# Heads of an attention layer: two or three unread products behind each lead fill, in place of one

**Profile.** The page is one execution under the profiler, slowest core; times in us unless marked ns, Lnnn a source line. Parts: engine busy times, 40 slices in busy tenths (PEclk is TensorE's granted clock), DMA queues, the critical chain, the costliest instruction groups (busy, mean ns, idle before and its releaser), DMA issues. The chain is left out here.

```text
span 1102.7 us, 23124 instructions
## 1 busy us (share of the span) xinstructions
PE 923.1 (84%) x8499; PEld 686.4 (62%) x8499; DVE 814.1 (74%) x1760; ACT 637.2 (58%) x1455; POOL 492.1 (45%) x666
## 2 busy tenths in 40 slices
PE   3026999999569999999999999999984599999930
PEld 1025888888357755666566656656573499888820
DVE  3895565655589877999999999999358656556657
ACT  1662444443367626888888888888848344444400
POOL 2725777775356521223232232323310377777620
PEclk9557999999689987999999999999997599999965
DMA  8824565554638672446466464553258433333258
GB/s 302 303 83 120 191 223 214 204 199 152 210 121 279 198 220 65 97 113 145 106 141 120 112 143 98 115 122 81 68 168 324 135 103 101 106 102 104 93 196 294
DMA packets 101550, 172.81 MB, mean 157 GB/s; under 512 B 17664, under 2 KB 65408, under 8 KB 101440
## 3 DMA queue, kind: packets, MB, share of 16 engines
q1 hardware_dynamic: 87808, 134.09, 41.8%
q0 software_dynamic: 13632, 37.24, 10.3%
HBM read 101.55 MB, written 69.47 MB: 155 GB/s over the span
## 5 line engine op out<-in xcount | busy, mean ns | idle before, releaser
L1968 ACT ACTIVATE spare<-h_psS 128x512 f32<-128x512 f32 x576 | 308.9, 598 | 60.2 <-PE h_psS L1853 51.9
L1996 DVE TENSOR_REDUCE h_part<-h_psM 128x2 f32<-128x1024 f32 (+3 forms) x256 | 252.8, 1019 | 16.2 <-PE h_psM L1828 7.7
L2027 POOL TENSOR_SCALAR_AFFINE_SELECT spare<-spare 128x256 f32<-128x256 f32 x256 | 99.5, 407 | 273.9 <-ACT spare L1968 273.9
L903 PE MATMUL m_psG<-wgu,m_x_hi 128*128 x568 | 191.9, 419 | 1.7 <-DVE m_x_lo L976 1.0
L1853 PE MATMUL h_psS<-h_QT,h_KT 49*128 49x512 f32 x720 | 177.8, 388 | 0.4 <-DMA h_QT<-h_row 0.3
L1884 PE MATMUL h_psO<-spare,a_VP 128*17 128x256 f32 (+3 forms) x3072 | 169.0, 330 | 0.5 <-POOL spare L2027 0.4
L863 POOL DMA_INDIRECT ys<-m_y,m_slot_u x142 | 140.1, 987 | 58.3 <-issue 36.5
L1828 PE MATMUL h_psM<-h_KT,h_QT 48*128 48x128 f32 (+1 forms) x720 | 158.7, 388 | 0.0
L857 POOL DMA_INDIRECT m_xg<-xn,m_slot_u x138 | 133.4, 967 | 47.3 <-issue 38.1
L965 ACT ACTIVATE m_act_g<-m_psG 128x256 f32<-128x256 f32 x142 | 54.8, 386 | 140.6 <-PE m_psG L903 140.6
L1853 PEld LDWEIGHTS h_psS<-h_QT,h_KT 49*128 49x128 f32 x720 | 92.0, 186 | 49.6 <-ACT spare L1968 27.4
(11 more groups left out here) (256 smaller groups left out, 1513.4 us busy)
## 6 DMA issues: line engine op xcount, KB each, us to landing
xn<-spare SPq DMA_DIRECT2D x16, 512.0 KB, 4.4
wg_d<-wgu SPq DMA_DIRECT2D x16, 512.0 KB
results<-ys SPq DMA_DIRECT2D x16, 512.0 KB, 5.6
a_KD<-spare SPq DMA_DIRECT2D x32, 256.0 KB, 3.2
a_OD<-spare SPq DMA_DIRECT2D x128, 64.0 KB, 2.5
wgu<-wg_d SPq DMA_DIRECT2D x16, 512.0 KB, 10.6
last<-ys SPq DMA_DIRECT2D x16, 512.0 KB
h_KT<-a_KD SPq DMA_DIRECT2D x60, 132.0 KB
```

Of the source, the lines that this page charges most:

```text
L903: m = pe.matmul(out, s[:, c, :], ww[c], start=(n == 0), stop=(n == 3 * CC - 1))
L1968: act.activation(prob[k % NP][:, h, :], psS[x % NS][:, :], ACT.Exp).then_inc(s_read, 1)
L1996: m = dve.tensor_reduce(out, psM[k % NM][:, :, at:at + n], AX.X, ALU.max, negate=True)
L2027: m = pool.affine_select(block, block, [[0, 2], [1, P]], ALU.is_ge, 0.0, 0, -1)
```

**Starting point.**

- time, median of 3 runs: 1103.77 us (1102.64 to 1105.8)
- the profiled execution's own time: 1104.38 us
- its span in the profile: 1102.7 us
- TensorE busy: 923.1 us, 84%
- VectorE busy: 814.1 us, 74%
- ScalarE busy: 637.2 us, 58%
- GpSimd busy: 492.1 us, 45%
- mean granted TensorE clock: 0.905
- unread products in the lead: 15, from 397.4 to 416.1 us

**Task.**

```python
q = jnp.concatenate([q_c, _apply_rope(q_e, cos, sin)], axis=-1)
k = jnp.concatenate([k_c, _apply_rope(k_e, cos, sin)], axis=-1)
scores = jnp.einsum('bhqd,bhkd->bhqk', q, k) * scale          # b 4, h 16, q and k 1024, d 16
scores = jnp.where(causal[None, None], scores, -jnp.inf)
att = jax.nn.softmax(scores, axis=-1)
y = jnp.einsum('bhqk,bhkd->bhqd', att, v)
```

**Patch.** Each of the lead's fifteen fills has three unread products of 128x512 behind it, and two where one of the fill's pieces takes mask products, in place of one. By the table FILLS, steps 0, 1, 2, 7 and 8 of a pair have masks, so in the lead (steps 0 to 8, then 0 to 5 of the next pair) eight fills get two and seven get three: 37 unread products in place of 15.

```diff
     FILLS = (((0, 0, 128), (2, 0, 384)), ((1, 0, 256), (5, 512, 256)), ((3, 0, 512),), ((4, 0, 512),), ((5, 0, 512),),
              ((6, 0, 512),), ((7, 0, 512),), ((4, 512, 128), (6, 512, 384)), ((7, 512, 512),))
...
+    def masked(self, i):
+
+        return any(first + n == (qt + 1) * P for qt, first, n in self.FILLS[i])
+
...
                 for k in range(PER + 1):
                     most(k, 0, 1)
-                    unread(1)
+                    unread(2 if order.masked(k % PER) else 3)
                 across(0, psS[NS - 1]).then_inc(row_turned, 1)
                 for k in range(PER + 1, L):
                     most(k, 0, 1)
-                    unread(1)
+                    unread(2 if order.masked(k % PER) else 3)
                 pe.wait_ge(cleared, 1)
                 pe.wait_ge(row_done, 1)
```

**Outcome.** New time over old: 0.9924, so faster.

With two or three unread products behind each lead fill the kernel takes 1095.44 us (median of five, 1093.4 to 1097.98); the kernel before took 1105.8 us beside it (median of five, 1102.64 to 1108.04). The ratio is estimated at 0.9924, with a 95% interval of 0.99 to 0.9948: 0.8% faster, about 8.4 us, and clear of the noise (the two medians alone lie 10.4 us apart). The profiled execution took 1096.47 us, with a span of 1094.8 us against 1102.7 us.

What follows compares the result with a forecast made beforehand. VectorE's reductions pace the lead at TensorE's whole clock, but TensorE at half speed has no slack there, and it fills the heads. Lead -1.3 and heads -2.6 to -3.5 us were summed to -4.5: 1099.3 us, range 1095 to 1108.

Steps and rivals of the forecast that it cites:

- The mechanism: Lead and heads: 22 added unread products keep TensorE busy, its clock stays whole, and both stretches shorten, 4.5 us in all.
- the sum: Lead's -1.3 us plus heads' -2.6 to -3.5 us, reaching the kernel's end: put at -4.5 us.
- The clock holds if TensorE is kept busy in the lead: Lead: clock expected to hold, since 800 to 820 us held 1.00 with 18.46 of 20.00 us busy.
- The added products cost next to nothing at the whole clock: Lead: an unmasked fill keeps TensorE about 1.17 us, level with the reduction's 1.15, so products fill idle time.
- The lead's gain: Lead's second part: shrinks from 14.2 us towards VectorE's 12.5 to 12.7 plus waits, about 12.9: -1.3 us.
- The heads' gain: 416.6 to 430.0 us: eleven reductions took 13.4 us, need 9.9 or 10.8 at the settled pace: -2.6 to -3.5 us.
- The strongest way to slower: Lead: clock falls at the same point regardless; 17 added products cost 0.46 us each, +7.8 us: 1111.6 us; chance of slower 0.18.

**Why the prediction was right, and where its sum was short.**

The mechanism held: TensorE kept its clock, and the lead and the heads both became shorter. The size did not: a gain of 4.5 us was forecast and about 8.4 us measured, and 1095.44 us lies only 0.4 us above the lower end of the forecast range, 1095 to 1108 us. The step that failed is the sum: both of its terms were too small, the lead's (1.3 us, measured 2.3) and the heads' (2.6 to 3.5 us, measured 4.3), and about 1.3 us between the spans was in neither.

The main cause is TensorE's clock. In the kernel before it was granted 0.50 of its speed (1.2 of 2.4 GHz) from 402.6 to 430 us, half of that in the lead and half in the heads; with the change it was granted 1.00 throughout both, and the stretch from the first fill to the last exponential went from 401.5 to 394.9 us, 6.6 of the 7.9 us between the two profiled spans. Four variants show that it is the clock and not the products as such. With fifteen products added as two behind every fill the clock stayed whole and the kernel took 1094.62 us; with as many added behind the last ten fills alone it was low for 10 us in the heads and the kernel took 1100.89 us. Without any unread product it was low for 41 us, and that stretch took 404.7 us; that execution took 1103.52 us, while the kernel's median, 1100.12 us, lies below the 1103.4 us of the kernel before. The one gain on it that the traces show is the lead, 17.5 against 19.8 us. All executions, traced or not, say the same of the clock: its mean was 0.899 to 0.911 in 29 executions of the kernel before, and 0.917 to 0.923 in the thirteen with at least two products behind each fill, with no overlap. With products added behind some of the fills only it was 0.908 to 0.922.

**The clock holds if TensorE is kept busy in the lead: right.** The prediction read that TensorE, busy 3.91 of the first 5.00 us, then fell to half speed, and that a later stretch held the whole clock at 18.46 of 20.00 us busy. With the change the lead is 17.39 of 17.40 us busy at 1.00; with two products behind every fill it is 16.41 of 17.10 us busy, also at 1.00. With products added behind the first five fills alone the clock fell behind the fills that had one each, at 411.4 us. The Trainium skill, in "TensorE: Matmul & The Clock Gate", section "A second HAM failure mode: psum-queue depth-cycling", describes a kernel in which "the PE micro-idles between MM groups frequently enough that HAM oscillates" (HAM is its name for what gates the clock). The trace of the kernel before agrees so far as the fall goes: TensorE was idle 0.18 to 0.31 us before each of the four fills ahead of the fall that waited for VectorE to read a buffer.

**The added products cost next to nothing at the whole clock: right.** The estimate was 1.17 us of TensorE per unmasked fill beside 1.15 us of VectorE. Measured: fills 1.18 us apart, reductions of 1.16 us. With two products in place of three behind the unmasked fills TensorE's lead took 17.1 in place of 17.5 us, so the seven third products cost it about 0.4 us between them; VectorE ended its last lead reduction 18.3 us after the first fill in both, and the third products bring nothing that these runs show.

**The lead's gain, put at 1.3 us: measured 2.3 us.** The sum let the lead's second part shrink from 14.2 us to VectorE's 12.5 to 12.7 us of work there and a wait or two, 12.9 us; it took 11.9 us. From 5.58 us after the first fill to the end of VectorE's last lead reduction, the same reductions before and then after (busy time of PE, PEld, DVE, ACT and POOL, then PEclk; the count after takes in the start of the next reduction):

```profile
402.40:417.39 14.99, 14.95 (x62) 6.09 (x63) 13.45 (x15) 1.55 (x2) 0.00 (x0) 0.51 0.56 138
```

```profile
401.85:414.58 12.73, 12.72 (x79) 5.00 (x78) 12.70 (x16) 1.87 (x3) 0.00 (x0) 1.00 0.52 141
```

VectorE's 1.5 us of waiting went, as forecast, and no wait was left. But its work, taken as fixed, shrank too, from 13.45 to 12.70 us: the lead's last three reductions took 3.76 us where they followed TensorE at half speed and 3.48 us back to back. What the unread products of before cost at half speed shows in the kernel without any: its lead took 17.5 us as well, low clock and all. So one product behind each fill was the worst of these choices for the lead: too few to hold the clock, and at half speed enough to make TensorE the slower engine.

**The heads' gain, put at 2.6 to 3.5 us: measured 4.3 us.** It was sized by the eleven reductions of a stretch of 13.4 us that ended where the clock came back. The first of the eleven belongs to the lead, and the stretch ends 1.2 us before the next reduction can start. The eleventh of the heads' own reductions starts, before and then after, at

```profile
431.16 2.36 DVE L1996 TENSOR_REDUCE h_part<-h_psM 128x2 f32<-128x1024 f32 x2 [0.87 <-PE h_psM L1828]
```

```profile
423.80 2.36 DVE L2000 TENSOR_REDUCE h_part<-h_psM 128x2 f32<-128x1024 f32 x2 [0.43 <-PE h_psM L1832]
```

That is 14.57 and 10.07 us after the first scores product, 4.5 us apart. The first sixteen exponentials, which took 14.40 and take 10.10 us, agree. From the first scores product to the last exponential it is 381.8 against 377.5 us. Both terms together were put at 4.5 us and came to 6.6 us.

**The rest, some 1.3 us between the spans, was not forecast and is not explained.** It lies ahead of the first fill (0.55 us) and behind the last exponential (0.7 us). Over the six traces the first fill started between 394.6 and 397.6 us and the part behind took 300.3 to 304.3 us, without relation to the change, so it is within what the stages around the stretch vary.

**The strongest way to slower, the clock falling anyway and 0.46 us for each product, did not occur in the changed kernel.** It assumed that the fall is fixed by what stands before it. With the first five fills as in the kernel before and products added only behind the others, the profiled execution held 1.00 through the whole lead. Why it held there and not in the kernel before, with the same work up to that point, is open; four of that kernel's ten executions took 1105.69 to 1105.93 us and may have had the fall in the lead, but have no trace. The price of an added product at half speed is not shown by itself: unmasked fills with one product stood 1.26 us apart at half speed in the kernel before, three products of 512 columns in all, which gives an estimate of 0.42 us each, beside the 0.46 us that was assumed. How few products would hold the clock is open too.

**What to carry to other kernels.**

Where TensorE waits for a slower engine in short gaps ahead of a stage that it bounds, read the granted clock of the stage behind: part of the cost of the gaps is paid there (4.3 of 6.6 us here). Idle time can be filled with products that nobody reads, but only up to the slower engine's pace; here one behind each fill neither held the clock nor came free once it had fallen. Size the gain by following the same operations from a fixed start, at the low and at the whole clock: a count or a busy time in a window that ends where the clock changes takes in work of the stage ahead and leaves out a wait behind.

**What the hardware showed that was not expected.**

In these traces a TensorE that was recorded busy stayed at half speed for long. In the kernel before it was busy 14.16 of 14.20 us and then 13.4 of 13.4 us and was still granted half; in the kernel without unread products it was busy all of the last 26 us of its low spell:

```profile
415.00:420.00 5.00, 5.00 (x38) 3.17 (x36) 3.87 (x6) 3.05 (x7) 1.53 (x4) 0.50 0.01 3
420.00:425.00 5.00, 5.00 (x45) 2.95 (x46) 3.01 (x4) 2.96 (x7) 0.00 (x0) 0.50 0.01 2
425.00:430.00 5.00, 5.00 (x49) 2.67 (x41) 3.09 (x3) 2.13 (x5) 0.94 (x3) 0.50 0.11 30
430.00:435.00 5.00, 5.00 (x40) 2.71 (x34) 1.87 (x4) 2.28 (x4) 0.64 (x2) 0.50 0.50 132
```

The low spells around the lead lasted 10, 17, 27 and 41 us in four kernels. The Trainium skill, "TensorE: Matmul & The Clock Gate", section "Part 1: The HAM clock gate (the "warmup" mystery)", tells of a clock that is throttled by default and released by activity; the two levels agree with these rows. The release does not, as far as busy time tells: 20.00 of 20.00 us busy went by at 0.50 in them, and for this kernel the measurement decides. Busy time is not the share of the array at work, and what brought the clock back no run here shows.
